# Four graph layers on eight cores: degrees and counts as ones columns of matmuls, H loaded early, weight splits and weighing moved

## The chip, the cores and the metric

One Trainium2 chip, all 8 of its cores, one batch element to a core; the cores don't talk to each other. The metric is device time in microseconds of the slowest core, as the median of the runs. On each core TensorE multiplies, VectorE, ScalarE and GpSimd work on tiles in SBUF, and SyncE issues all transfers. PSUM has eight banks of 512 fp32 columns.

## The reference, cut to what matters

With x of 1024x256 and adj of 1024x1024 to a core, `_ln` a normalization of each row, and every layer wrapped as `x = _ln(x + layer(x, adj))`:

```python
# L0
deg = sum(adj, -1); agg = adj @ x / max(deg, 1e-6); relu(concat([x, agg]) @ W.T)
# L1
Ah = adj + eye; dh = rsqrt(sum(Ah, -1)); relu((dh * Ah * dh.T) @ x @ kernel + bias)
# L2 (two hypergraph convolutions, layer norm with gamma and beta and relu between, plus x)
H = (adj != 0); w = adj[0, :]
Dn = 1 / (H @ w); Be = 1 / H.sum(0)        # 0 where the sum is 0
m = Be[:, None] * (H.T @ xw); out = Dn[:, None] * (H @ m) + b
# L3 (three plain layers)
x = relu(adj @ (x @ W1) + b1); x = relu(adj @ (x @ W2) + b2); adj @ (x @ W3) + b3
```

## The kernel before, in words

Every fp32 operand is split into a high part (fp32r) and a low part, the remainder: ScalarE casts the high part, VectorE subtracts it from the source, and a product is three matmuls (hi hi, lo hi, hi lo), or two with H, which is 0 or 1 and needs no low part. So each tile passes ScalarE, then VectorE, then TensorE. Rows of nodes are 8 tiles of 128 partitions; adj transposed is kept in A_hi and A_lo as 8 chunks of 1024 columns, loaded in halves h of 512 columns, in eight memory slots (four in `stage`, four in `spare`).

Each engine runs a program written out by hand; its instructions go strictly in the order written and wait on named semaphores (`Signal`), and a label such as ("L0", g) names one result in one PSUM bank. The order, and what the change touches:

- S0, XW, L0 (L576 on): x times the two weight halves of layer 0, then adjT chunks times S0. L0's first half goes chunk by chunk as they land; XW for groups 2 and 3 stands between the halves. `sum_adj` on GpSimd (L1453, L1456) adds up the chunks into `colsum`, and `degree` multiplies it by a column of ones (L561) for the row sums of adj. `beta_rows` makes a small product from a raw weight.
- Between the loads of the second half VectorE splits the chunk (L989), splits one weight (L1084, L1080) and marks the nonzeros of a chunk of the first half (`mark_low`, L1140); ScalarE sums the marks (L824, L846). `mark` (L1144) does the second half later. They give the counts Be.
- x1: VectorE scales and adds (L1118, L1129), takes statistics (L1033, L1043), ScalarE the root, VectorE inverts, GpSimd applies (L1465), ScalarE casts Q_hi (L749), VectorE makes Q_lo (L981). The diagonal of A gets the identity added on GpSimd (`add_identity`, L1478, L1482).
- U (x1 transposed times A with 1 on the diagonal), then L1, then x2 in pairs of tiles. Among these VectorE makes H (`make_h`, L1001) in 16 half chunks, loaded into five slots, and GpSimd multiplies each by row 0 of adj (`weigh`, L1504), which ScalarE sums (L869).
- T = H^T x2, edge tiles in four banks, two tiles e to a bank; Q is T times Be. Z = Q^T H^T with H^T made anew from A by `make_ht` (L1012) into a ring of three slots `ht`, matmuls on L681: chunk c = 8h + e is used by four 512-column matmuls of Z half h. Two steps of the next stage, ("h", 0) and ("h", 1), stand behind the third and the sixth chunk of the second half.
- h, hT, y (`rows_step`), T2, L2, then the three layers of L3, whose weights have long been split. `make_htl` (L1027) makes 256-column pieces of H^T for L2.

Of the kernel before, what the change touches and what calls it, by code (L numbers as in the profile page):

```python
# [35 lines left out]
HT_SLOTS = 3  # L36
NAT_SLOTS = [*range(SLOTS), 2 * SLOTS]
# [56 lines left out]
def job_labels():  # L94

    taken, ended = [], []

    def job(*labels):
        taken.extend(labels)
        ended.extend(labels)  # L100

    job(*(("S0", g) for g in PAIRS))
    job(("XW", 0), ("XW", 1), ("L0", 0), ("L0", 1), ("deg", 0), ("beta", 0))
    job(("XW", 2), ("XW", 3))
    taken += [("L0", 2), ("L0", 3), ("deg", 1)]
    ended += [("L0", 2), ("deg", 1), ("L0", 3)]
    taken += [*U_LABELS[:4], ("L1", 0), ("L1", 1)]
    ended += [*U_LABELS[:3], ("L1", 0), ("L1", 1), U_LABELS[3]]
    job(U_LABELS[4], ("L1", 2), ("L1", 3))
    job(*(("T", g) for g in PAIRS))  # L110
    taken += [("Z", h, f) for h in range(2) for f in range(FC)]
    ended += [("Z", 0, f) for f in range(FC)]
# [12 lines left out]
    job(*(("L2", g) for g in PAIRS))
    job(*(("V", h, f) for h in range(2) for f in range(FC)))
# [65 lines left out]
def build(nc, x, xT, adj, adjT, weights, rows, cols, eye, out):  # L192
    ctx = ExitStack()
    with ctx:
# [151 lines left out]
        def psum(label):  # L346
            return bank[place[label]]
# [1237 lines left out]
```

## Time and profile before

| | us |
|---|---|
| median of 3 runs | 281.01 (280.62 to 281.07) |
| profiled execution, span of the slowest core (core 1) | 280.0 |
| the same, spans of the other cores | 277.5 to 279.5 |
| TensorE busy | 252.2 (90%) |
| VectorE busy | 182.6 (65%) |
| ScalarE, GpSimd busy | 103.2, 90.8 |

The profiled execution has no time of its own beside its span; the median of the runs is 1.0 us above it, which is what lies around the span. How to read the rows: a slice is 7 us of the span; a busy share of an engine is an average over stages with different limits; the chain of work that ended last is followed back from the last instruction, so that its pieces, in order of time, are what set the end. Timeline rows give start and duration; matmuls overlap in the pipe, so it is the distance between their starts that counts.

### The profile page before, as it was taken

What the parts mean: (1) busy time and instruction counts of PE and PEld (TensorE: products, weight loads), DVE (VectorE), ACT (ScalarE), POOL (GpSimd) and SP (SyncE); (2) the same over time, 40 slices, a digit from 0 to 9 for tenths busy, and PEclk for the clock granted to TensorE, in tenths of its full rate; (3) what the DMA queues carried; (4) which work ended last, traced back from release to release, by engine and by line L of the source; (5) the groups of instructions that cost most, each with busy time, mean ns of one, the idle gap of its engine ahead of it and who ended that gap; (6) DMA issues with size and microseconds to landing.
All of it is one profiled execution on the core that took longest, in us unless ns stands there. A gap on an engine that the chain in (4) does not pass through costs nothing.

```text
span 280.0 us, 4283 instructions; the slowest of 8 cores (277.5 to 280.0 us)
## 1 busy us (share of the span) xinstructions
PE 252.2 (90%) x1608; PEld 231.0 (82%) x1608; DVE 182.6 (65%) x409; ACT 103.2 (37%) x235; POOL 90.8 (32%) x90
## 2 busy tenths in 40 slices
PE   3599974898898798799999999999999999999993
PEld 3599973887578697688889999998888988899993
DVE  2379999878899998777798608797604511132434
ACT  4385237618463336341355312311205712140000
POOL 0079991050874687600123312022740000000120
PEclk9999996699999799799999999999999999999999
DMA  6999992400048500000000000000000000000112
GB/s 154 218 225 265 298 250 101 138 0 2 0 107 163 146 1 0 2 0 0 0 4 0 2 1 2 0 2 0 0 0 2 0 0 2 0 0 2 39 40 75
DMA packets 9653, 15.69 MB, mean 56 GB/s; under 512 B 1056, under 2 KB 3744, under 8 KB 9632
## 3 DMA queue, kind: packets, MB, share of 16 engines
q1 hardware_dynamic: 9632, 15.41, 20.9%
q8 instruction: 13, 0.21, 0.3%
q14 instruction: 8, 0.07, 0.1%
HBM read 14.36 MB, written 1.05 MB: 55 GB/s over the span
## 4 chain that ended last, share of the span: by engine, by line
PE 57%; DVE 27%; ACT 4%; DMA 4%; issue 3%; POOL 2%; SPq 1%; DVEq 0%; POOLq 0%; ACTq 0%
PE bank L492 51%; PE bank L681 5%; DVE A_lo L989 5%; DVE slab L1001 4%; DVE P_lo L979 4%; DMA spare<-adjT_dram 4%; DVE stats L1033 2%; POOL xres L1465 2%; DVE W_lo L1084 2%; DVE y L1140 2%; DVE Q_lo L981 1%; PE bank L657 1%; ACT y L824 1%; DVE ytmp L1192 1%; DVE y L1118 1%
## 5 line engine op out<-in xcount | busy, mean ns | idle before, releaser
L1465 POOL TENSOR_SCALAR xres<-ytmp,negm,rstd 128x256 f32<-128x256 f32 x22 | 14.5, 668 | 89.7 <-DVE rstd L1057 89.7
L492 PE MATMUL bank<-A_hi,slab 128*128 128x512 f32 x128 | 39.7, 389 | 0.0
L492 PE MATMUL bank<-P_hi,slab 128*128 128x256 f32 x128 | 32.8, 294 | 3.5 <-DVE P_lo L979 3.5
L492 PE MATMUL bank<-P_lo,slab 128*128 128x256 f32 x128 | 32.4, 290 | 0.0
L492 PEld LDWEIGHTS bank<-P_hi,slab 128*128 128x128 f32 x128 | 25.6, 200 | 4.2 <-issue 4.2
L492 PE MATMUL bank<-W_hi,Q_hi 128*128 128x256 f32 x64 | 21.8, 341 | 7.4 <-DVE Q_lo L1092 4.5
L492 PEld LDWEIGHTS bank<-A_hi,slab 128*128 128x128 f32 x128 | 24.0, 188 | 4.9
L492 PE MATMUL bank<-P_hi,A_hi 128*128 128x256 f32 x64 | 20.2, 316 | 6.4 <-DVE A_lo L989 6.4
L492 PEld LDWEIGHTS bank<-P_lo,slab 128*128 128x128 f32 x128 | 25.7, 201 | 0.0
L770 ACT ACTIVATE std<-mv,eps 128x2 f32<-128x2 f32 (+2 forms) x24 | 7.1, 297 | 49.6 <-DVE mv L1043 49.6
L492 PE MATMUL bank<-A_lo,slab 128*128 128x512 f32 x64 | 24.9, 389 | 0.0
L492 PE MATMUL bank<-slab,A_hi 128*128 128x256 f32 x128 | 23.1, 283 | 0.0
L492 PEld LDWEIGHTS bank<-W_hi,Q_hi 128*128 128x128 f32 x64 | 14.5, 227 | 8.4 <-DVE Q_lo L1092 4.5
L979 DVE TENSOR_TENSOR slab<-ytmp,slab 128x512 fp32r<-128x512 f32 x8 | 5.5, 693 | 23.2 <-ACT slab L961 23.2
L492 PE MATMUL bank<-W_lo,Q_hi 128*128 128x256 f32 x64 | 20.3, 318 | 0.0
L492 PE MATMUL bank<-W_hi,Q_lo 128*128 128x256 f32 x64 | 20.3, 317 | 0.0
L492 PEld LDWEIGHTS bank<-slab,A_hi 128*128 128x128 f32 x128 | 20.0, 192 | 0.0
L492 PEld LDWEIGHTS bank<-P_hi,A_hi 128*128 128x128 f32 x64 | 13.3, 208 | 8.0 <-DVE A_lo L989 8.0
L492 PE MATMUL bank<-P_hi,A_lo 128*128 128x256 f32 x64 | 19.1, 299 | 0.0
L492 PE MATMUL bank<-P_lo,A_hi 128*128 128x256 f32 x64 | 19.1, 299 | 0.0
L492 PE MATMUL bank<-slab,A_lo 128*128 128x256 f32 x64 | 18.1, 283 | 0.0
L979 DVE TENSOR_TENSOR slab<-bank,slab 128x512 fp32r<-128x512 f32 x12 | 8.3, 692 | 14.9 <-ACT slab L749 14.9
(157 smaller groups left out, 719.8 us busy)
## 6 DMA issues: line engine op xcount, KB each, us to landing
stage<-adj_dram SPq DMA_DIRECT2D x13, 256.0 KB, 3.9
w_stage<-weights_dram SPq DMA_DIRECT2D x9, 256.0 KB, 9.6
spare<-adjT_dram SPq DMA_DIRECT2D x8, 256.0 KB, 9.5
stage<-adjT_dram SPq DMA_DIRECT2D x8, 256.0 KB, 9.0
xres<-x_dram SPq DMA_DIRECT2D x1, 1024.0 KB, 14.5
stage<-xT_dram SPq DMA_DIRECT2D x3, 256.0 KB, 8.5
stage_more<-adj_dram SPq DMA_DIRECT2D x3, 256.0 KB, 4.2
out_dram<-xres SPq DMA_DIRECT2D x3, 256.0 KB, 2.2
```

The source lines that it names most:

```text
L492: mm = nc.tensor.matmul(o, s, v, start=(start and i == 0), stop=(stop and i == len(passes) - 1), skip_group_check=True)
L657: mm = nc.tensor.transpose(psum(label)[:, P * j:P * (j + 1)], slot(t % SLOTS)[:, P * j:P * (j + 1)], eye_r[:].bitcast(F32))
L681: mm = nc.tensor.matmul(psum(("Z", h, f))[:], st[k], ht_slot(c), start=(e == 0 and k == 0), stop=(e == NT - 1 and k == 1), skip_group_chec ...
L770: nc.scalar.activation(std[:, i:i + len(norm[1])], v, ACT.Sqrt, bias=eps[:]).then_inc(std_ready.sem, std_ready.one(norm))
L824: nc.scalar.activation(low_marks(m), low_marks(m), ACT.Copy, accum_out=cnt[:, m:m + 1]).then_inc(low_counted.sem, low_counted.one(m))
L979: ins = nc.vector.tensor_tensor(lo_part, src, hi_part.bitcast(F32), ALU.subtract)
L989: nc.vector.tensor_tensor(adj_chunk(A_lo, h, m), slot(slot_of(J_ADJ(h, m))), adj_chunk(A_hi, h, m).bitcast(F32), ALU.subtract)\
L1001: nc.vector.tensor_scalar(slab[:, N * n + HALF * e:N * n + HALF * (e + 1)], slot(slot_of(J_NAT(n, e))), 0.0, None, ALU.not_equal)\
L1033: ins = nc.vector.bn_stats(stats[:, 6 * (stat_slot(norm) + k):6 * (stat_slot(norm) + k + 1)], src)
L1084: ins = nc.vector.tensor_tensor(W_lo[:, c + a:c + HALF], raw_weight(i)[:, a:HALF], W_hi[:, c + a:c + HALF].bitcast(F32), ALU.subtract)
L1140: nc.vector.tensor_scalar(low_marks(m), adj_chunk(A_hi, 0, m).bitcast(F32), 0.0, None, ALU.not_equal).then_inc(low_marked.sem, low_marked. ...
L1465: ins = nc.gpsimd.tensor_scalar(d, s, negm[:, i + k:i + k + 1], rstd[:, i + k:i + k + 1], ALU.add, ALU.mult)
```

## The change

What it does:

1. Degrees: P_hi gets two more columns of ones for each tile (`WIDE` = 258), set once by a memset. L0's passes with P_hi are 258 columns wide, so column 256 of a bank is the row sum of A; each of the eight L0 tiles now has a bank of its own. `sum_adj`, `degree` and the sums on ScalarE are gone. Degrees are read in three groups (`DEGREES`: tiles 0 to 3, 4 and 5, 6 and 7).
2. Counts: T does the same (`count_edges`), so that column 256 is the count of an edge; eight banks, one for each e; `invert_counts` for each pair of e. `mark_low` and `mark` are gone.
3. Memory: one ring of eight slots (`stage`, `RING`) serves all loads, H's half chunks too, whose first eight are asked for behind x, and `make_h` is spread over the x1 stage. `ht` has four slots. `w_row` and `diag_t` (the diagonal blocks of adj transposed, a new input) have memory of their own; the identity is added to `diag_t` on VectorE, and `diag_t` is loaded again later.
4. Weights: only that of L1 is split in L0; those of L2 (`W_LATE`) come through the ring and are split between x1 and U; those of L3 (`W_LAST`) are loaded into `w_row` and `diag_t` after the weighing and split behind the Z splits.
5. Weighing: eight VectorE instructions (`weigh`, with a sum over 1024 columns) behind the splits of T, in place of sixteen GpSimd and sixteen ScalarE ones.
6. XW for all groups ahead of L0; beta_rows between the Z halves; the restored diagonal's low part in the Z stage; 24 pieces of H^T for L2 ahead of T2's splits, where there were 14.

The core of the diff:

```diff
@@ job order on TensorE
-    job(("XW", 0), ("XW", 1), ("L0", 0), ("L0", 1), ("deg", 0), ("beta", 0))
-    job(("XW", 2), ("XW", 3))
+    at(0, *(("S0", g) for g in PAIRS))
+    at(4, *(("XW", g) for g in PAIRS))
+    at(0, *(("L0", t) for t in range(NT)))
@@ L0
-                        product(psum(label)[:, F * (i % 2):F * (i % 2 + 1)], (A_hi[:, a:a + P], A_lo[:, a:a + P]), nm(P_hi, P_lo, m),
-                                m == 0 and (i % 2 == 0 or h == 1), m == NT - 1, (bank_done, label) if done else None)
+                        product(psum(label)[:, 0:WIDE], (A_hi[:, a:a + P], A_lo[:, a:a + P]), with_ones(m),
+                                m == 0, m == NT - 1, (bank_done, label) if m == NT - 1 else None, psum(label)[:, 0:F])
@@ T
-            to_edges("T", range(NT))
+            count_edges(range(0, 4), range(0, 4))
+            count_edges(range(0, 4), range(4, 8))
+            count_edges(range(4, 6), range(0, 8))
+            count_edges(range(6, 8), range(0, 8))
@@ SyncE
             sp.dma_start(xres[:].rearrange("p (t c) -> p t c", t=NT), x.rearrange("(t p) c -> p t c", p=P)).then_inc(x_in, 16)
+            sp.dma_start(diag_t[:], adjD).then_inc(diag_in, 16)
+            load_weight(W_L1)
+            for n, e in NAT[:RING]:
+                load_adj(n, e)
             sp.dma_start(rows_sb[:], rows).then_inc(rows_in, 16)
             sp.dma_start(w_row[:], adj[0:1, :].broadcast_to([P, N])).then_inc(w_in, 16)
-            for n, e in NAT:
+            for n, e in NAT[RING:]:
                 load_adj(n, e)
+            for i in W_LATE:
+                load_late_weight(i)
+            sp.wait_ge(diag_split.sem, diag_split.at(1))
...
+            sp.dma_start(diag_t[:], adjD).then_inc(diag_in, 16)
+            sp.wait_ge(weighed, 1)
+            load_weight(W_L3)
+            load_weight(W_L3 + 1)
+            sp.wait_ge(back_split.sem, back_split.at(1))
+            load_weight(W_L3 + 2)
@@ VectorE, second half of L0
             for m in range(NT):
                 refill(1, m)
-                split_weight(W_ORDER[2 + m])
-                mark_low(m)
@@ VectorE, behind the last split of T
-            make_ht(7)
-            dve.wait_ge(weight_summed.sem, weight_summed.at(NAT[-1]))
-            link(nc.vector.tensor_tensor(dn[:], weight_of[:, 0:NT], weight_of[:, NT:2 * NT], ALU.add))
+            def weigh(n):
+                hits = slab[:, N * n:N * (n + 1)].bitcast(F32)
+                link(nc.vector.tensor_tensor_reduce(stage_pair(n), hits, w_row[:], 1.0, 0.0, ALU.mult, ALU.add, dn[:, n:n + 1]))
+            for n in range(NT):
+                weigh(n)
+                if n >= 4:
+                    make_ht(3 + n)
@@ VectorE, Z, behind the Z splits
+            for i in W_LAST:
+                split_weight(i)
             for c in range(NT + 4, 2 * NT - 2):
                 make_ht(c)
@@ GpSimd
-            for h, m in ADJ:
-                sum_adj(h, m)
-            add_identity(0)
```

Where the instructions stand. VectorE in the second half of L0, before (y is the memory of the marks, A_lo and W_lo the low parts):

```order
L989 TENSOR_TENSOR A_lo<-spare,A_hi 128x512 [waits adj_hi]
L1084 TENSOR_TENSOR W_lo<-w_stage,W_hi 128x512 [waits w_hi_done]
L1140 TENSOR_SCALAR y<-A_hi 128x512 [waits low_counted]
L989 TENSOR_TENSOR A_lo<-spare,A_hi 128x512 [waits adj_hi]
L1084 TENSOR_TENSOR W_lo<-w_stage,W_hi 128x512 [waits w_hi_done]
L1140 TENSOR_SCALAR y<-A_hi 128x512 [waits low_counted]
```

and now, with what follows up to the degrees:

```order
L999 TENSOR_TENSOR A_lo<-stage,A_hi 128x512 [waits adj_hi] x12
L1144 CAST eye_r<-ytmp 128x128 [waits const_in]
L1092 TENSOR_TENSOR W_lo<-ytmp,W_hi 128x512 [waits w_hi_done]
L1149 TENSOR_TENSOR diag_t<-diag_t,eye_r 128x1024 [waits diag_in,const_made]
L1011 TENSOR_SCALAR slab<-stage 128x512 [waits stage_full4]
L1011 TENSOR_SCALAR slab<-stage 128x512 [waits stage_full5]
L1011 TENSOR_SCALAR slab<-stage 128x512 [waits stage_full6]
L1011 TENSOR_SCALAR slab<-stage 128x512 [waits stage_full7]
L1073 COPY deg<-banks 128x4 [waits bank_done,x_in]
```

Seven weight splits and eight marks left the loop; one weight split, the diagonal and four H marks (slab) came in between it and the degrees.

VectorE around the last splits of T and the Z matmuls, before (ht is a chunk of H^T for Z):

```order
L981 SCALAR_TENSOR_TENSOR Q_lo<-bank,be,Q_hi 128x256 [waits hi_ready,be_ready]
L981 SCALAR_TENSOR_TENSOR Q_lo<-bank,be,Q_hi 128x256 [waits hi_ready]
L1012 TENSOR_SCALAR ht<-A_hi 128x512 [waits ht_used] x3
L1274 TENSOR_TENSOR dn<-weight_of 128x8 [waits weight_summed]
L1275 TENSOR_SCALAR rdeg<-dn 128x8 [waits dve_step]
```

and now, in the middle of that place, from the fourth of the eight weighings (each an ISA with a second one that stores the sum in dn) to the sixth:

```order
L1261 ISA stage,dn<-slab,w_row 128x1024 [waits dve_step]
L1261 ISA dn 128x1
L1261 ISA stage,dn<-slab,w_row 128x1024 [waits dve_step]
L1261 ISA dn 128x1
L1022 TENSOR_SCALAR ht<-A_hi 128x512 [waits ht_used,dve_step]
L1261 ISA stage,dn<-slab,w_row 128x1024
L1261 ISA dn 128x1
L1022 TENSOR_SCALAR ht<-A_hi 128x512 [waits ht_used,dve_step]
```

The block on VectorE that ends this place now, from H^T chunk 11 to chunk 13 (P_lo are the Z splits, W_lo the weights of L3):

```order
L1022 TENSOR_SCALAR ht<-A_hi 128x512 [waits bank_done]
L989 TENSOR_TENSOR P_lo<-banks,P_hi 128x4x128 [waits hi_ready] x2
L1092 TENSOR_TENSOR W_lo<-w_row,W_hi 128x512 [waits w_hi_done] x2
L1092 TENSOR_TENSOR W_lo<-diag_t,W_hi 128x512 [waits w_hi_done]
L1022 TENSOR_SCALAR ht<-A_hi 128x512 [waits ht_used] x2
```

Before, three chunks of H^T followed each other behind the last split of T; now the fifth weighing stands ahead of the first of them, and three weight splits ahead of chunks 12 and 13.

## Rows read from the trace of the kernel before

**Rows 1.** The page's slices of 7 us: busy tenths of TensorE, traffic in GB/s

```profile
PE   3599974898898798799999999999999999999993
...
GB/s 154 218 225 265 298 250 101 138 0 2 0 107 163 146 1 0 2 0 0 0 4 0 2 1 2 0 2 0 0 0 2 0 0 2 0 0 2 39 40 75
```

**Rows 2.** Chain that ended last, in order of time: start, us, engine and line

```profile
77.63 0.44 DVE Q_lo L981
...
136.00 1.81 PE bank L681 x8
...
162.29 113.32 PE bank L492 x752
```

**Rows 3.** Stretches: length, busy us of each engine, clock, DMA share, GB/s

```profile
43.60:52.20 8.60, 5.27 (x18) 4.09 (x19) 8.36 (x19) 7.91 (x20) 0.00 (x0) 0.50 0.37 109
...
78.40:115.20 36.80, 30.15 (x212) 28.25 (x212) 34.83 (x70) 16.96 (x47) 26.85 (x24) 0.95 0.34 79
```

**Rows 4.** VectorE's timeline in L0's second half: start, us, line, out<-in

```profile
38.79 1.78 DVE L989 TENSOR_TENSOR A_lo<-spare,A_hi 128x512 fp32r<-128x512 f32 x1
40.50 1.76 DVE L1084 TENSOR_TENSOR W_lo<-w_stage,W_hi 128x512 fp32r<-128x512 f32 x1
...
43.58 0.68 DVE L989 TENSOR_TENSOR A_lo<-spare,A_hi 128x512 fp32r<-128x512 f32 x1
44.18 0.68 DVE L1084 TENSOR_TENSOR W_lo<-w_stage,W_hi 128x512 fp32r<-128x512 f32 x1
```

**Rows 5.** GpSimd's timeline in the same stretch

```profile
33.93 6.09 POOL L1456 TENSOR_TENSOR colsum<-colsum,stage 128x512 f32<-128x512 f32 x4
```

**Rows 6.** Timeline in T: matmuls, and two chunks of H^T on VectorE

```profile
115.78 0.41 PE L492 MATMUL bank<-P_hi,slab 128*128 128x256 f32 x1
...
115.99 0.41 PE L492 MATMUL bank<-P_lo,slab 128*128 128x256 f32 x1
...
118.66 0.75 DVE L1012 TENSOR_SCALAR ht<-A_hi 128x512 fp32r<-128x512 f32 x2
118.72 0.28 PE L492 MATMUL bank<-P_hi,slab 128*128 128x256 f32 x1
...
118.84 0.28 PE L492 MATMUL bank<-P_lo,slab 128*128 128x256 f32 x1
```

**Rows 7.** Instructions on the tile colsum from 28 to 47 us

```profile
L561 PE MATMUL bank<-ones,colsum x8: 169/250/250, 33.5 to 34.2; 128*128 128x1 f32 x8
```

**Rows 8.** Timeline of all engines: the norm of x1's tiles 4 and 5

```profile
65.30 0.15 DVE L1066 COPY deg<-bank 128x4 f32<-128x4 f32 x1
...
66.33 0.86 DVE L1118 SCALAR_TENSOR_TENSOR y<-bank,rdeg,y 128x256 f32<-128x256 f32 x2
...
67.22 0.69 DVE L1129 SCALAR_TENSOR_TENSOR y<-y,xres 128x512 f32<-128x512 f32 x1
...
69.76 1.37 POOL L1465 TENSOR_SCALAR xres<-y,negm,rstd 128x256 f32<-128x256 f32 x2 [7.04 <-DVE rstd L1057]
...
71.22 0.91 ACT L749 ACTIVATE Q_hi<-xres,dh 128x256 fp32r<-128x256 f32 x2 [1.83 <-POOL xres L1465]
```

**Rows 9.** Tile stage, 40 to 105 us: its transfers of 256 KB

```profile
DMA to landing us min/median/max: 2.8/3.9/5.9
```

**Rows 10.** TensorE's timeline: the first matmul of L1 and of Z

```profile
84.75 0.39 PE L492 MATMUL bank<-W_hi,P_hi 128*128 128x256 f32 x1 [1.10 <-DVE P_lo L979]
...
120.39 0.40 PE L681 MATMUL bank<-ht,Q_hi 128*128 128x512 f32 x1
```

**Rows 11.** Groups by line and shape on VectorE: count, busy us, mean ns, idle

```profile
L1129 DVE SCALAR_TENSOR_TENSOR y<-y,xres 128x1024 f32<-128x1024 f32 x1 | 1.2, 1226 | 0.1
```

**Rows 12.** ScalarE's timeline: the read of a sum

```profile
80.92 0.19 ACT L869 ACTIVATION_READ_ACCUMULATOR spare<-spare 128x1 f32 x1
```

**Rows 13.** Timeline at the end of T2

```profile
174.78 3.69 DVE L981 SCALAR_TENSOR_TENSOR Q_lo<-bank,be,Q_hi 128x256 fp32r<-128x256 f32 x8
...
176.51 0.28 PE L492 MATMUL bank<-Q_hi,ht 128*128 128x256 f32 x1
```

More of the change, by code:

```diff
@@ L35 @@
 SLOTS = 4
-HT_SLOTS = 3
-NAT_SLOTS = [*range(SLOTS), 2 * SLOTS]
+RING = 8
+WIDE = F + 2
 WCH = 10
@@ L109, in job_labels, with at @@
[L109 to L112, printed above, removed]
+    def at(first, *labels):
+        opened.extend((label, (first + i) % 8) for i, label in enumerate(labels))
+    at(0, *(("S0", g) for g in PAIRS))
+    at(4, *(("XW", g) for g in PAIRS))
+    at(0, *(("L0", t) for t in range(NT)))
+    job(*(("S0", g) for g in PAIRS), *(("XW", g) for g in PAIRS), *(("L0", t) for t in range(NT)))
@@ L132, in job_labels @@
+    at(7, *ring)
+    at(0, *(("A3", g) for g in PAIRS))
     job(*(("A3", g) for g in PAIRS))
-    job(*(("L3", g) for g in PAIRS[:-1]), *(("L3 tile", t) for t in LAST))
-    return taken, ended
+    last = [*(("L3", g) for g in PAIRS[:-1]), *(("L3 tile", t) for t in LAST)]
+    at(4, *last)
+    job(*last)
+    return opened, ended
 def split_labels():
@@ L551, in spread_T @@
                             (bank_done, label) if m == NT - 1 else None)
-            def degree(h):
-                label = ("deg", h)
-                open_bank(label)
-                pe.wait_ge(adj_summed.sem, adj_summed.at((h, NT - 1)))
-                pe.wait_ge(const_made, 2)
-                for i in range(4):
-                    a = HALF * h + P * i
-                    mm = nc.tensor.matmul(psum(label)[:, i:i + 1], colsum[:, a:a + P], ones[:], start=True, stop=True)
-                mm.then_inc(bank_done.sem, bank_done.one(label))
             def beta_rows():
@@ L1156, in _, with make_some @@
+            made = iter(NAT)
+            def make_some(n):
+                for _ in range(n):
+                    make_h(*next(made))
+            make_some(4)
+            dve.wait_ge(x_in, 16)
+            degrees(DEGREES[0])
+            dve.wait_ge(deg_ready.sem, deg_ready.at(DEGREES[0]))
             x1_read(NORMS[0])
-            dve.wait_ge(x_in, 16)
             x1_sum(NORMS[0])
+            x1_read(NORMS[1])
             moments(NORMS[0])
+            invert_degrees(DEGREES[0])
+            x1_sum(NORMS[1])
@@ L1160, in _ @@
             invert(NORMS[0])
[L1162 to L1164 removed]
             diag(0)
+            moments(NORMS[1])
+            make_some(1)
+            invert(NORMS[1])
+            make_some(1)
             x1_split(NORMS[0])
[L1168 to L1170 removed]
```

646 lines of the change are left out of this document (290 added, 356 removed).

## The prediction

> **What bounds the kernel now.** I read the busy slices of the page first, then the chain of work that ended last in order of time, then the stretches by engine, then single instructions. The slices [rows 1] show TensorE at nine tenths from slice 17 on and ragged before it. The chain agrees: from 115.2 us it is TensorE without a break, from 162.29 to 275.6 us in one piece of 113.32 us [rows 2]. Nothing in that last part is shortened by this change, so all of its worth lies ahead of the marks 136.0 + 1.81 = 137.8 us, where the last Z matmul ends [rows 2]. Before 115 us VectorE is the engine that is full: 34.83 of 36.8 us between 78.4 and 115.2 us, with GpSimd at 26.85 [rows 3]. Two things fill it. It does side jobs (marking nonzeros for counts, splitting weights), and each of its operations takes longer while GpSimd runs: the A_lo split of 128x512 took 1.78 us with GpSimd in its sums (four in 6.09 us) and 0.68 us right after they had ended, and the operation behind it started 1.71 us after it (38.79 to 40.50) in the one case and 0.60 (43.58 to 44.18) in the other [rows 4, 5].
>
> **The change, part by part.** I follow the marks at which TensorE can go on, in us of the profiled execution.
>
> L0. The four GpSimd column sums per half go, and with them the slow form; in the second half of L0 each chunk costs VectorE one split, 8 x 0.6 = 4.8 us in all, where it had a split, a weight split and a mark, until 52.2 us; TensorE was busy 5.27 of the last 8.6 us of it, at half its clock [rows 3]. What is late next is TensorE: two XW groups (24 matmuls of 256 columns) now stand in front of the first L0 half. A 256-column matmul starts every 0.12 us at full clock and every 0.21 us at low [rows 6]. The first half ended at 33.5 us (its degree matmul starts there) [rows 7]; now 33.3 + 24 x 0.12 = 36.1, and the second half, 96 matmuls, 36.1 + 11.5 = 47.6 us. Two of three passes are now 258 columns wide: by ratio 0.001 us each, nothing; bound below, a rival above. Degree, beta and sum matmuls leave the path, under 1 us in all, already in this.
>
> Transfers. The x1 chain now stands behind four H marks on VectorE, so behind this traffic: 0.5 MB of weights, 1.05 xT, 4.2 adjT, 1.05 x, 0.5 diagonals, 0.26 of L1, 1.05 for four H chunks, 8.7 MB. The slices moved 154, 218, 225, 265, 298 and 250 GB/s in 7 us each [rows 1], 8.1 MB by 35 us: the fourth H chunk is in at about 37.3 us, and VectorE starts the degrees at 38.1. Later chunks have their memory free early, so I price them at nothing; if the queue is slower, every us goes onto the next paragraph.
>
> x1. One pair of tiles ran from the degree copy at 65.30, over the scaled read at 66.33, the sum at 67.22 and GpSimd at 69.76, to ScalarE at 71.22 [rows 8]; with two splits that is 7.0 us. The first two pairs interleave: 7.0 plus the second one's read and sum (0.82 + 1.44), the diagonal (0.7) and a mark that GpSimd holds (0.8) make 10.8. Then 7.0, then 7.0 with a second diagonal, 7.7: 38.1 + 10.8 + 7.0 + 7.7 = 63.6 us. TensorE is through the earlier U tiles at 47.6 + 54 x 0.227 = 59.9, or 61.8 with the wait for the second diagonal, so VectorE sets this. Before, the same split ended at 77.63 + 0.44 = 78.1 [rows 2].
>
> L1 and T. VectorE has four H marks left (1.3 us); the moved weight splits stand ahead of the U splits on both engines: 4 on ScalarE, the last of them on a transfer that can only be issued at about 62 us and takes 2.8 to 5.9, median 3.9 [rows 9]. So 62.0 + 3.9 + 0.6, then two U copies and splits: L1 starts at 68.5, where it was 84.75 [rows 10]. They cost about nothing, since TensorE has U work until 68.3. From there TensorE has no wait that I find: L1 2 x 1.45, rest of U 39 x 0.12, L1 2.9, T 128 x 0.12 = 15.4, in all 26 us, T ends at 94.5. The x2 norms, which TensorE waited for up to 2 us each, lie beside it, as make_h is gone from among them. Before, Z began at 120.39 [rows 10]: 25.9 us are won here.
>
> Z. Here most of a new cost falls due. The inverse counts are now made pair by pair after T: two small operations 0.4, two ScalarE copies 0.93, two splits 0.8 [rows 8], 2.15 us a pair from 91.6 on, with three chunks of H^T of 0.35 (two started within 0.75) [rows 6]: VectorE is free at 101.4, and TensorE already waits a little for chunk 6. Then five weighings stand ahead of chunk 7. The nearest row for one is the two-source operation of 128x1024, 1226 ns [rows 11]; the order shows a second instruction that stores the sum, for which ScalarE's 0.19 us read is nearest [rows 12]. I take 1.4 us with the semaphore between (bounds: 1.26, and 2.4 if it runs at half rate). Chunk 7 at 101.4 + 7.0 + 0.35 = 108.75, chunks 8 to 10 each 1.75 later, 114.0; four small links and the mask 1.0, the two diagonal subtractions 1.2, chunk 11, two Z splits: h can start at 117.8. Then VectorE waits for the third L3 weight: issued after the diagonals at 116.3, landed 119.6 (2.8 to 3.9), ScalarE 0.6, VectorE 0.6, chunk 12 at 121.2. TensorE meanwhile: the first h step 1.36 at full clock and 2.6 at low (after the stop that ended at 115.2 us it ran at 0.21 us a matmul, and at 0.12 by 118.72 [rows 6]), chunk 3 of the second half to 121.6, two chunks 1.8, second h step 1.36, two chunks 1.8: Z ends at 126.6 against 137.8. Of 25.9 us won, 14.7 are given back.
>
> Tail. Before T2's splits VectorE now makes 24 instead of 14 left chunks, 10 x 0.21, less 1.28 for the diagonals that left: about 1 us later, where the splits started at 174.78 and TensorE needed the first at 176.51 [rows 13]. Most of it fits; I charge 0.2.
>
> **A rule against the change.** A two-source operation on fp32 data in SBUF ran 1024 elements in 1226 ns [rows 11], the same per element as a plain subtraction; it stored no sum. The Trainium skill, page "Vector Engine (DVE) Microarchitecture Reference", section "Points that are easy to get wrong", says that this form "with two non-bf16 SBUF sources halves throughput", as both read ports are taken and none is left for the accumulator. For the form without a sum the trace disagrees; by that rule the sum would be 278.
>
> **Rivals.** (a) Weighing at half rate. For: the new instruction accumulates while reading two fp32 tiles; against: the 1226 ns row. Each weighing 1.0 us more, all eight ahead of chunk 12: +8, 278. (b) Transfers or norms later: if H chunks land 2 to 4 us late, the x1 chain and all behind it move, 272 to 275. For: SyncE's queue was late before too, GB/s fell to 101 when its waits held it [rows 1]; against: the first H loads now wait only for splits that are made before their turn comes. (c) The opposite: marks, links and the clock cost less, or the L3 weights are in before VectorE asks, 264 to 267. (d) Slower than before: the 258-column matmuls run at another rate. The 512-column form starts every 0.227 us (8 in 1.81) [rows 2]; were each of the 192 wide ones that slow, +0.108 us: L0 ends 13.8 us later, which hides some 3 us behind the x1 chain, and T 6.9 later: 10.6 + 6.9 on top of mine gives 287. It passes the old time from about 0.07 us a matmul. For: no row has this width; against: 256 and 512 scale with columns. (e) The change doesn't do what it says (VectorE still held by GpSimd in L0): nothing speaks for it, GpSimd has no work there; within (b).
>
> **How the numbers follow.** The span 280.0 less 11.2 plus 0.2 is 269.0; the median of the runs, 281.0, lies 1.0 above the span, so 270.0 us. Chances: 0.52 for mine (267 to 273), 0.23 (a), 0.12 (b), 0.09 (c), 0.04 (d). A range of 265.5 to 278.5 takes in mine, (a), (b) and part of (c). A measurement can tell 0.2%, 0.6 us, from no change. Faster 0.95, within 0.01, slower 0.04.
>
> **What would show it.** Right: GpSimd idle to about 44 us, A_lo splits at 0.6 to 0.7 us, Z beginning near 94.5 us, a TensorE stop of some 6 us before ht chunk 7, a second one before chunk 12 with VectorE waiting for ScalarE's last weight, and from there a chain of TensorE alone, about 149 us long. Wrong: weighings of over 2 us; 258-column matmuls that start over 0.13 us apart; TensorE waits for x2 splits in T; VectorE idle on stage transfers between 36 and 60 us; or no stop in Z at all.

## The result, and the profile after

| | us |
|---|---|
| forecast | 270.0 (265.5 to 278.5) |
| median after | 272.54 (271.52 to 273.6, 4 runs) |
| median before, same chip | 281.04 (280.62 to 282.33, 4 runs) |
| ratio | 0.9685, 95% interval 0.9651 to 0.9719 |
| profiled execution after: own time, span (core 0) | 271.52, 269.6 |

The kernel is 3.2% faster, inside the range and 2.5 us above the forecast. The ratios here and below are of undisturbed executions alone, while the medians below take in one slower execution each of weigh_early (270.03 us, the one its profile is of) and combined (286.26 us).

The page of the changed kernel, slices of 6.7 us [rows 1], shows TensorE broken in two places where it was ragged over seventeen slices: slices 7 and 8 (the start of x1), and slices 16 and 17 (the weighings). GpSimd is idle until slice 8.

```profile
PE   2899995499999995499999999999999999999993
...
POOL 0000000422024100001244210133900000000120
PEclk9999999689999999589999999999999999999998
...
GB/s 136 163 281 252 254 318 255 206 118 126 72 0 2 1 0 0 2 117 0 0 2 1 2 0 2 0 2 1 0 0 2 0 0 4 1 0 2 39 39 78
```

The chain that ended last, in order of time (start, us, what), has a transfer at its first break, where TensorE stood at L0's end, the norms of x1 behind it, TensorE alone through L1 and most of T, the splits of T's results, the weighings at the second break, and TensorE again [rows 2]. The last piece is 152.48 + 112.73, the same 113 us as before.

```profile
25.25 12.97 DMA ytmp<-weights_dram
39.51 1.22 DVE diag_t L1149
...
50.29 1.96 DVE Q_lo L991 x4
...
58.35 0.88 DVE Q_lo L991 x2
...
66.03 0.88 DVE Q_lo L991 x2
...
72.30 12.26 PE banks L521 x103
84.61 10.72 PE banks L521 x88
...
105.90 1.23 DVE stage L1261
107.17 1.23 DVE stage L1261
...
152.48 112.73 PE banks L521 x752
```

VectorE's timeline at the first break answers to [rows 4]: the splits of A are unhurried now, 1.35 us for two, and then VectorE stands 8.00 us for ScalarE's half of the L1 weight, which waited for that transfer. The degrees start at 41.99. This core is the last of the eight at that place: the others start the degrees between 37.72 and 41.09 us, and each starts Z 56.0 us after them.

```profile
29.42 1.35 DVE L999 TENSOR_TENSOR A_lo<-stage,A_hi 128x512 fp32r<-128x512 f32 x2 [0.99 <-ACT A_hi L792]
...
38.90 0.69 DVE L1092 TENSOR_TENSOR W_lo<-ytmp,W_hi 128x512 fp32r<-128x512 f32 x1 [8.00 <-ACT W_hi L818]
39.51 1.22 DVE L1149 TENSOR_TENSOR diag_t<-diag_t,eye_r 128x1024 f32<-128x1024 f32 x1
40.65 1.43 DVE L1011 TENSOR_SCALAR slab<-stage 128x512 fp32r<-128x512 f32 x4
41.99 0.16 DVE L1073 COPY deg<-banks 128x4 f32<-128x4 f32 x1
```

TensorE's timeline (start, us, line, out<-in, the wait ahead in brackets) shows both stops: its last L0 matmul at 43.58 and the first of U at 51.15, after 7.29 us; then ht chunk 7, after 5.50 us.

```profile
43.58 0.28 PE L521 MATMUL banks<-P_hi,A_lo 128*128 128x258 f32 x1
...
51.15 0.76 PE L521 MATMUL banks<-A_hi,Q_hi 128*128 128x512 f32 x1 [7.29 <-DVE Q_lo L991]
...
97.99 0.39 PE L713 MATMUL banks<-ht,Q_hi 128*128 128x512 f32 x1
...
105.64 0.40 PE L713 MATMUL banks<-ht,Q_lo 128*128 128x512 f32 x1
111.54 0.77 PE L713 MATMUL banks<-ht,Q_hi 128*128 128x512 f32 x1 [5.50 <-DVE ht L1022]
```

The stretches [rows 3] (columns: length, busy us of PE, PEld, DVE, ACT and POOL, clock, DMA share, GB/s): behind L0 TensorE is busy 1.31 of 8.6 us while the transfers run at 241 GB/s; in L1 and T it is busy throughout, with VectorE at 18.44 of 24.3 where it had been at 34.83 of 36.8; in the weighings it is busy 1.17 of 6.9 and the granted clock falls to a mean of 0.68; from 128.2 on it never stops.

```profile
43.60:52.20 8.60, 1.31 (x6) 0.95 (x5) 7.56 (x25) 2.40 (x6) 2.92 (x4) 0.81 0.85 241
71.00:95.30 24.30, 24.01 (x203) 23.64 (x202) 18.44 (x58) 6.21 (x17) 5.44 (x8) 1.00 0.00 1
104.40:111.30 6.90, 1.17 (x4) 0.68 (x4) 6.73 (x12) 0.00 (x0) 0.00 (x0) 0.68 0.00 0
128.20:265.20 137.00, 137.00 (x924) 126.34 (x923) 66.98 (x182) 38.74 (x79) 25.21 (x33) 1.00 0.02 7
```

### The profile page after: what moved, and what is told of

The parts are those of the page before. It is cut to its first block, busy times and chain, and to the rows that moved or that the text cites. A ratio compares the mean times of both kernels' runs of the same rounds, so it can differ in the third digit from the quotient of the medians.

```text
span 269.6 us, 4157 instructions; the slowest of 8 cores (265.5 to 269.6 us)
## 1 busy us (share of the span) xinstructions
PE 244.2 (91%) x1592; PEld 222.1 (82%) x1592; DVE 158.4 (59%) x422; ACT 83.2 (31%) x173; POOL 37.3 (14%) x54
## 4 chain that ended last, share of the span: by engine, by line
PE 61%; DVE 17%; DMA 12%; ACT 3%; issue 3%; POOL 2%; SPq 2%; ACTq 0%; POOLq 0%; DVEq 0%
PE banks L521 59%; DMA ytmp<-weights_dram 5%; DMA stage<-adjT_dram 3%; DVE stage L1261 3%; DMA stage<-xT_dram 3%; DVE Q_lo L991 3%; ACT Q_hi L783 2%; POOL xres L1453 2%; PE banks L713 1%; PE banks L689 1%; DVE stats L1041 1%; DVE y L1119 1%; DVE y L1130 1%; DMA diag_t<-weights_dram 1%; DVE slab L1011 1%
## 5 line engine op out<-in xcount | busy, mean ns | idle before, releaser
L521 PE MATMUL banks<-A_hi,slab 128*128 128x512 f32 x128 | 39.8, 389 | 0.0
L521 PE MATMUL banks<-P_hi,slab 128*128 128x258 f32 (+1 forms) x128 | 30.7, 282 | 0.0
L521 PE MATMUL banks<-P_lo,slab 128*128 128x256 f32 x128 | 30.6, 281 | 0.0
L521 PEld LDWEIGHTS banks<-A_hi,slab 128*128 128x128 f32 x128 | 24.0, 188 | 4.9
L521 PE MATMUL banks<-W_hi,Q_hi 128*128 128x256 f32 x64 | 20.3, 317 | 6.0 <-DVE Q_lo L1101 4.6
L521 PE MATMUL banks<-A_lo,slab 128*128 128x512 f32 x64 | 24.9, 389 | 0.0
L521 PEld LDWEIGHTS banks<-P_hi,slab 128*128 128x128 f32 x128 | 24.2, 189 | 0.2 <-issue 0.2
L521 PEld LDWEIGHTS banks<-P_lo,slab 128*128 128x128 f32 x128 | 24.0, 188 | 0.0
L521 PE MATMUL banks<-slab,A_hi 128*128 128x256 f32 x128 | 23.1, 283 | 0.0
L521 PEld LDWEIGHTS banks<-slab,A_hi 128*128 128x128 f32 x128 | 20.0, 192 | 0.0
L521 PEld LDWEIGHTS banks<-W_hi,Q_hi 128*128 128x128 f32 x64 | 13.1, 205 | 7.2 <-DVE Q_lo L1101 4.6
## 6 DMA issues: line engine op xcount, KB each, us to landing
rows_sb<-rows_dram SPq DMA_DIRECT2D x1, 640.0 KB, 11.2
```

What stands on the lines that cost most here:

```text
L521: mm = nc.tensor.matmul(to, s, v, start=(start and i == 0), stop=(stop and i == len(passes) - 1), skip_group_check=True)
```

## The experiments

Two questions. Where did the gain come from: GpSimd out of VectorE's way, or VectorE's own side jobs? And what do the two stops that remain cost? Each kernel is compared with the kernel before on the same chip, and times against the changed kernel go by the ratios (272.5 is 0.9685).

| run | median us | before | ratio (95%) | less than before, by the ratio |
|---|---|---|---|---|
| before_small_sums | 273.11 | 281.92 | 0.9689 (0.9662 to 0.9716) | 8.8 |
| before_small_side | 274.86 | 281.92 | 0.9753 (0.9735 to 0.977) | 7.0 |
| before_small_weigh | 274.43 | 281.92 | 0.9738 (0.9721 to 0.9756) | 7.4 |
| before_small_both | 266.15 | 281.79 | 0.9444 (0.9415 to 0.9472) | 15.7 |
| after_sums | 276.04 | 281.79 | 0.9814 (0.9778 to 0.9849) | 5.2 |
| l1w_late | 272.89 | 281.21 | 0.9696 (0.9661 to 0.973) | 8.5 |
| degrees_first | 269.97 | 281.21 | 0.9594 (0.9559 to 0.9628) | 11.4 |
| x_alone | 269.88 | 281.21 | 0.9582 (0.9543 to 0.962) | 11.8 |
| w3_late | 274.28 | 281.92 | 0.9745 (0.9723 to 0.9767) | 7.2 |
| weigh_early | 265.57 | 281.21 | 0.9429 (0.9394 to 0.9463) | 16.1 |
| combined | 263.30 | 281.79 | 0.9318 (0.928 to 0.9355) | 19.2 |
| combined2 | 262.31 | 281.79 | 0.9314 (0.9294 to 0.9333) | 19.3 |

**Where the gain comes from: L0.** The first edit makes GpSimd's part small, the second that of VectorE's side jobs.

```diff
-                    ins = nc.gpsimd.tensor_tensor(acc, acc, s, ALU.add)
+                    ins = nc.gpsimd.tensor_tensor(acc[:, 0:2], acc[:, 0:2], s[:, 0:2], ALU.add)
```

> The kernel before, with GpSimd's column sums of adj on 2 columns of each chunk instead of 512; all waits stay, and every other instruction keeps its size. The degrees are left wrong by this. Theory (contention): VectorE's A_lo and weight splits in L0 take 1.7 us each because GpSimd runs beside them, and 0.6 to 0.7 without it. Then the eight rounds of split, weight split and mark cost 1.8 us instead of 4.9 (three of them) and 1.6, TensorE has no waits left in L0, whose end moves from 52 to 47 or 48, and the time falls by 5 to 6 us, to 275. Rival (work): VectorE is held by the side jobs themselves, and GpSimd changes little: 280.

```diff
-                    ins = nc.vector.tensor_tensor(W_lo[:, c + a:c + HALF], raw_weight(i)[:, a:HALF], W_hi[:, c + a:c + HALF].bitcast(F32), ALU.subtract)
+                    z = HALF if i in (W_L0, W_L0 + 1) else 2
+                    ins = nc.vector.tensor_tensor(W_lo[:, c + a:c + z], raw_weight(i)[:, a:z], W_hi[:, c + a:c + z].bitcast(F32), ALU.subtract)
...
-                nc.vector.tensor_scalar(low_marks(m), adj_chunk(A_hi, 0, m).bitcast(F32), 0.0, None, ALU.not_equal).then_inc(low_marked.sem, low_marked.one(m))
+                nc.vector.tensor_scalar(low_marks(m)[:, 0:2], adj_chunk(A_hi, 0, m)[:, 0:2].bitcast(F32), 0.0, None, ALU.not_equal).then_inc(low_marked.sem, low_marked.one(m))
```

> The kernel before, with VectorE's side jobs in L0 made small: the low part of every later weight on 2 columns (those of W_L0 stay), the marks of adj's first half on 2 columns, and ScalarE's sums of these; low parts and counts are left wrong. GpSimd's sums stay. Both theories of the forecast need the chunk round on VectorE to be the limit. If it is, a round is 1.7 us for the split beside GpSimd and under 0.5 for the rest, L0 ends at 47 to 48 as TensorE's own work sets it, and the time falls by 5 to 6 us as well, to 275: then contention and side jobs are two halves of one cause, and taking away either one gives the whole gain in L0. Rival: even the small jobs wait, for weights or for ScalarE, and the gain is under 2 us, 279 to 280.

Both come out above the 5 to 6 us expected, at 8.8 and 7.0: either part alone, made small, relieves L0, since a round of three VectorE operations is long only when both are there. Without the sums the rounds go at 1.6 to 1.8 us, but for one of 3.8 beside `add_identity`, and the degrees are read at 43.2 instead of 52.16. VectorE's timeline of before_small_side says how GpSimd holds it. A subtraction of two columns took 1.25 us while GpSimd added, and 0.15 us at 33.93, in the 0.84 us in which GpSimd stood idle.

```profile
29.64 0.68 DVE L989 TENSOR_TENSOR A_lo<-spare,A_hi 128x512 fp32r<-128x512 f32 x1
30.25 1.25 DVE L1085 TENSOR_TENSOR W_lo<-w_stage,W_hi 128x2 fp32r<-128x2 f32 x1
31.41 0.16 DVE L1142 TENSOR_SCALAR y<-A_hi 128x2 f32<-128x2 f32 x1
31.48 0.68 DVE L989 TENSOR_TENSOR A_lo<-spare,A_hi 128x512 fp32r<-128x512 f32 x1
32.09 1.25 DVE L1085 TENSOR_TENSOR W_lo<-w_stage,W_hi 128x2 fp32r<-128x2 f32 x1
...
33.93 0.15 DVE L1085 TENSOR_TENSOR W_lo<-w_stage,W_hi 128x2 fp32r<-128x2 f32 x1
```

GpSimd's timeline of the same kernel:

```profile
28.15 5.17 POOL L1458 TENSOR_TENSOR colsum<-colsum,spare 128x512 f32<-128x512 f32 x3
34.16 1.27 POOL L1458 TENSOR_TENSOR colsum<-colsum,stage 128x512 f32<-128x512 f32 x1 [0.84 <-DMA stage<-adjT_dram]
```

So it is a wait, not a slower rate: GpSimd added 1.10 us to a subtraction of two columns (1.25 less 0.15) and the same to one of 512 (1.78 less 0.68 in [rows 4]). The marks of 128x512, which read one tile, were held too. VectorE's timeline of the kernel before has one beside the sums and one behind them, and ahead of these a P_lo split with one of its two inputs in PSUM, which kept its 0.68 us beside them:

```profile
19.55 0.68 DVE L979 TENSOR_TENSOR P_lo<-bank,P_hi 128x512 fp32r<-128x512 f32 x1
...
32.56 1.51 DVE L1140 TENSOR_SCALAR y<-A_hi 128x512 f32<-128x512 f32 x1
...
44.78 0.42 DVE L1140 TENSOR_SCALAR y<-A_hi 128x512 f32<-128x512 f32 x1
```

The marks of two columns took 0.16 us, but each came right behind a subtraction that had just waited, or in GpSimd's pause, so they say nothing against this. The Trainium skill, page "SBUF — State Buffer", section "Who interferes with whom", has this as an exclusive lock on ports that VectorE shares with GpSimd: a VectorE instruction with two SBUF inputs contends with a GpSimd instruction that reads SBUF, and so does one in a mode that uses both of VectorE's ports, which `tensor_scalar` can enter and where the one that comes second "fully blocks". The three rows agree.

**And in L1 and T.** GpSimd's products with row 0 of adj, on two columns:

```diff
-                nc.gpsimd.tensor_tensor(weighed_in(k), slab[:, N * n + HALF * e:N * n + HALF * (e + 1)].bitcast(F32), w_row[:, HALF * e:HALF * (e + 1)], ALU.mult)\
+                nc.gpsimd.tensor_tensor(weighed_in(k)[:, 0:2], slab[:, N * n + HALF * e:N * n + HALF * e + 2].bitcast(F32), w_row[:, HALF * e:HALF * e + 2], ALU.mult)\
```

> The kernel before, with GpSimd's sixteen products of H and row 0 of adj on 2 columns instead of 512; ScalarE still sums whole pieces. The node weights are left wrong by this. Theory: the same slowing of VectorE stands between 78 and 115 us: there the mark of an H chunk took 841 ns and a P_lo split of 128x256 976, where the changed kernel's P_lo split, with GpSimd idle, took 420. Some 13 x 0.4 + 8 x 0.5 us and more come off VectorE, and TensorE's waits in L1 and T, 10 us, shrink to under 4: Z starts at 112 to 115 instead of 120.4, and the time is 273 to 276. Rival: H's loads and ScalarE's sums, which stay, pace this stretch: under 2 us, 279 to 281.

It held: 7.4 us, and on the last core Z starts at 113.3 instead of 120.4. From L1's start to Z's the slowest core took 35.6 us before, 30.4 here and 25.7 in the changed kernel (medians of the eight cores 34.9, 27.8 and 25.7): GpSimd is the larger part of that gain. The rest goes with the marks and `make_h` that the change moved away, which no run isolates. The groups on VectorE from 78.4 to 115.2 us, first of the kernel before (count, busy us, mean ns, idle), then of before_small_weigh: a P_lo split falls from 976 to 418 ns and a mark from 841 to 420.

```profile
L1001 DVE TENSOR_SCALAR slab<-stage 128x512 fp32r<-128x512 f32 x13 | 10.5, 841 | 0.0
L979 DVE TENSOR_TENSOR P_lo<-xres,P_hi 128x256 fp32r<-128x256 f32 x8 | 7.5, 976 | 1.2 <-ACT P_hi L749 1.2
```

```profile
L1001 DVE TENSOR_SCALAR slab<-stage 128x512 fp32r<-128x512 f32 x12 | 4.9, 420 | 4.1 <-DMA stage<-adj_dram 4.1
L979 DVE TENSOR_TENSOR P_lo<-xres,P_hi 128x256 fp32r<-128x256 f32 x8 | 3.0, 418 | 1.2 <-ACT P_hi L749 1.2
```

Both GpSimd edits at once:

> The kernel before, with GpSimd's column sums and its products of H and row 0 of adj both on 2 columns; degrees and node weights are left wrong. Alone the first took 8.8 us off and the second 7.5. Theory: they slow two stretches one after the other, and the gains add up: 281.9 - 16.3 = 265.6, 7 us below the changed kernel, which took the same work off GpSimd but laid the weighing on VectorE at a place where TensorE waits for it. Rival: once L0 is short, transfers or ScalarE's sums pace the making of H, and together they give 11 to 12: 270.

15.7 us, against 16.3 from the single medians: they add up. This kernel, in which GpSimd's work is only made small, so that degrees and node weights come out wrong, is 2.5% below the changed kernel (0.9444 / 0.9685). The change has this gain and more, and gives some of it back.

**GpSimd put back.** Sixteen adds of 128x512 beside L0 in the changed kernel:

```diff
+            for k, (h, m) in enumerate(ADJ):
+                pool.wait_ge(adj_hi.sem, adj_hi.at((h, m)))
...
+                nc.gpsimd.tensor_tensor(acc, acc.bitcast(F32) if m else chunk_, chunk_, ALU.add).then_inc(summed, 1)
```

> The changed kernel with one thing put back: sixteen adds of 128x512 on GpSimd beside L0, as the kernel before had them, into memory that nobody reads. They wait for ScalarE's A_hi only and hold nobody but the first diagonal copy. The output is whole. Theory: in the changed kernel VectorE has one split a chunk in L0 and then stands idle for 8 us on a transfer until 38.9, so its splits may take 1.7 us without harm in the second half; in the first half, with S0's splits between, up to 2 us are lost at TensorE, and these end in the same wait: 0 to 1.5 us slower than the changed kernel's 272.5. Rival: contention alone made L0 long; then L0 ends near 48 to 52 again instead of 43.6, and the time is 277 to 281.

Theory and rival both missed. It is 3.6 us slower than the changed kernel, between the two. L0 did get long: seven splits of A fill 29.48 to 41.1, 1.66 us each, and L0's last matmul starts at 51.40 instead of 43.58. But of those 7.8 us the wait behind L0 swallows 4.4: it is 2.87 us now where it was 7.29. VectorE's timeline, and the first of U on TensorE's:

```profile
29.48 11.63 DVE L1001 TENSOR_TENSOR A_lo<-stage,A_hi 128x512 fp32r<-128x512 f32 x7
...
45.40 0.15 DVE L1075 COPY deg<-banks 128x4 f32<-128x4 f32 x1
...
54.55 0.76 PE L522 MATMUL banks<-A_hi,Q_hi 128*128 128x512 f32 x1 [2.87 <-DVE Q_lo L993]
```

**The first stop.** The L1 weight's split moved behind x1, on ScalarE and VectorE:

```diff
-            split_weight(W_L1)
             dve.wait_ge(const_made, 3)
...
             make_some(4)
+            split_weight(W_L1)
             for i in W_LATE:
```

> The changed kernel with one thing moved: ScalarE and VectorE split the weight of L1 behind the x1 stage instead of ahead of it; no transfer is moved. VectorE waited 8.0 us for that split, until 38.9. Theory A: the transfer of this weight alone held the x1 stage; without it VectorE goes on at about 37 (the diagonals, issued 0.6 us ahead of it) and the four H marks, so the degrees start at 38 to 39 instead of 42.0 and the time falls by 3 to 4 us, to 269. Theory B: all transfers of that stretch share the same traffic and come in together; the diagonals land at 36.9, the four H chunks at 39 to 40, so VectorE only changes what it waits for, the degrees start near 40.3 and the time falls by 1.5 to 2 us, to 270.7.

Nothing measurable is gained (0.9696 against 0.9685), so both theories missed in size; of the cause theory B is borne out. VectorE waits for other transfers of the same traffic, one after the other. On core 0, shown here, the degrees start 1.1 us sooner than on core 0 of the changed kernel, at 40.89, but the cores of one execution differ by more than that: over all eight they start at 38.8 to 41.8 (median 40.9), in the changed kernel at 37.7 to 42.0 (median 39.5). So they start no sooner.

```profile
37.24 1.22 DVE L1148 TENSOR_TENSOR diag_t<-diag_t,eye_r 128x1024 f32<-128x1024 f32 x1 [5.71 <-DMA diag_t<-adjD_dram]
38.42 0.43 DVE L1011 TENSOR_SCALAR slab<-stage 128x512 fp32r<-128x512 f32 x1
39.26 0.43 DVE L1011 TENSOR_SCALAR slab<-stage 128x512 fp32r<-128x512 f32 x1 [0.41 <-DMA stage<-adj_dram]
```

Next, the degrees ahead of everything that is not needed for them, the wait for x behind them, and the L1 weight's split behind x1 as in l1w_late:

```diff
-            make_some(4)
-            dve.wait_ge(x_in, 16)
             degrees(DEGREES[0])
...
+            x1_read(NORMS[1])
+            dve.wait_ge(x_in, 16)
             x1_sum(NORMS[0])
...
             moments(NORMS[1])
+            add_diag()
...
+            make_some(2)
```

> As the kernel with the late L1 weight, and besides the identity add and the four H marks ahead of the degrees go behind them, into gaps of the x1 norms; again no transfer is moved. Of the transfers only x, issued at 24.2 and in at 35.2, is then needed at the start of x1. Theory: the x1 stage hangs on what stands ahead of it in VectorE's order. The degrees start at 31, the first sum at 35.3 and the first Q_lo near 44 instead of 50.3; TensorE waits 1 to 2 us behind L0 instead of 7.6, L1 starts near 66.5 instead of 72.3, and the time falls to 266 to 267. Rival: the x1 stage is bound by its own chain and by L0's end, so that TensorE starts sooner but waits between the pairs, and L1 starts at 69 to 70: 269 to 270.

On core 0 the degrees start at 32.18 and the wait of 7.29 us is gone, but the time falls by 2.6 us, not 6: TensorE now waits inside x1 and for the first U split, 1.40, 1.88 and 2.40 us from start to start, and works at the pace of the norms. Behind the last of these waits its matmuls of 256 columns started 0.21 us apart until 69.9, where they start every 0.12 otherwise. On the last of the eight cores L1 starts at 68.8 instead of 72.3 and Z at 96.0 instead of 98.0 (on core 0 at 66.58 and 93.8). The rival was nearer.

> As the kernel with the degrees first, and SyncE issues the H loads only when x and the diagonals are in. Theory: x (1 MB, issued at 24.2, landed 35.2) was slow because the H loads issued from 28 on took part of the traffic of some 300 GB/s; alone x and diagonals, 1.5 MB, and the L1 weight need some 6 us, so x lands at 31 to 32, the first Q_lo comes 3 us sooner than in the kernel with the degrees first, but L0's end at 43.6 then is the limit: TensorE waits under 1 us there, and the time is 1 to 2 us lower than that kernel's. Rival: x lands at 34 to 35 all the same, as it waits behind the adjT chunks ahead of it in the queues, the H chunks come 5 us later, marks of H hold the later pairs of x1, and the time is the same or 1 to 3 us higher than that kernel's.

```diff
             load_weight(W_L1)
+            sp.wait_ge(x_in, 16)
+            sp.wait_ge(diag_in, 16)
```

The same time (0.9582 against 0.9594). With the degrees first, VectorE's last wait there is for TensorE's first four L0 tiles (2.91 us, until 32.18, in degrees_first), not for x, so the time can't tell what the loads of H took from x. The traces can: x (1 MB) took 9.5 to 11.7 us from issue to landing on the eight cores of x_alone, and landed at 32.0 to 34.7. With the loads of H behind it, it took 10.4 to 13.1 in degrees_first and 9.5 to 11.3 in the changed kernel. So these loads cost x nothing that stands clear of the spread, and the theory that x alone would land at 31 to 32 missed.

**The second stop.** The weighings spread out:

```diff
-            for n in range(NT):
-                weigh(n)
...
             for g in PAIRS[1:]:
                 invert_counts(g)
+                weigh(4 + g)
                 edges("T", (2 * g, 2 * g + 1))
```

> The changed kernel with its eight weighings taken out of the block behind T's splits: one goes into the norm of x1's last pair, one behind the U splits, one ahead of x2's last split, one behind the beta columns, and four, one a pair, between the inverse counts and the splits of T. Theory: the block is what stops TensorE from 105.6 to 111.5 us and lets its clock fall, and the time is the position of the block, not VectorE's sum of work. Then ht chunk 7 is made near 107 us at the latest (four pairs, each 0.4 us later, 104.6 + 1.6 + 0.4), the stop of 5.9 us shrinks to under 2, the L3 weights land ahead of the Z splits, and Z ends near 121.5 instead of 128.2: 266.0 us, 6 to 7 below the changed kernel's 272.5. Rival: the work is only moved, TensorE waits for x2's splits in T instead (T ends 2 to 4 us later than 98.0) and for the pairs of T; then Z ends near 126 and the time is 270 to 272.

It held: 7.0 us less than the changed kernel (7.2 by the ratios), the largest gain of a single edit to it. A weighing of 1.2 us between the inverse counts and the splits made a pair only 0.26 us longer (splits 2.64 us apart, 2.38 before), as VectorE stood there 0.91 us for ScalarE anyway. From the degrees to Z's end it takes 79.5 to 80.9 us on the eight cores, where the changed kernel took 86.2 to 86.7. VectorE's timeline of core 0 (span 262.2 us); chunk 7 is among the four of 105.89, and Z ends at 120.9. In the stretch 104.4 to 111.3 TensorE is now busy 5.57 us, at full clock.

```profile
102.46 0.88 DVE L991 SCALAR_TENSOR_TENSOR Q_lo<-banks,be,Q_hi 128x256 fp32r<-128x256 f32 x2
...
103.85 1.20 DVE L1178 CUSTOM_DVE_ANT_0 stage<-slab,w_row 128x1024 f32<-128x1024 f32 x1
104.98 0.08 DVE L1178 DVE_READ_ACCUMULATOR2_ANT dn<- 128x1 f32 x1
105.10 0.88 DVE L991 SCALAR_TENSOR_TENSOR Q_lo<-banks,be,Q_hi 128x256 fp32r<-128x256 f32 x2
105.89 1.42 DVE L1022 TENSOR_SCALAR ht<-A_hi 128x512 fp32r<-128x512 f32 x4
```

The splits of the L3 weights, which I had forecast as a stop of their own:

```diff
-            for i in W_LAST:
-                split_weight(i)
             for c in range(NT + 4, 2 * NT - 2):
...
             for s in range(EARLY_H, STEPS):
+                if s == EARLY_H + 2:
+                    for i in W_LAST:
+                        split_weight(i)
```

> The changed kernel with the splits of the three L3 weights on ScalarE and VectorE two row steps behind Z instead of among its last chunks of H^T; no transfer is moved. The forecast had them as a second stop of TensorE. The trace of the changed kernel shows only 0.5 us of waiting left there, as the first row step starts at 120.1 and covers VectorE's wait. So 0.3 to 1 us less, 272. Rival: the splits on VectorE (1.9 us) and its wait (0.55) did hold chunks 12 and 13 and the row steps behind them, 2.5 us on the path: 270.

Both missed, in sign: 0.6% slower than the changed kernel. Z took 29.8 us instead of 30.2, but in the row steps VectorE is on TensorE's path, and three splits there (134.10 to 136.36 on VectorE's timeline) make TensorE wait 1.60 us for the Q_lo split behind them (last line, TensorE's timeline).

```profile
134.10 1.74 DVE L1093 TENSOR_TENSOR W_lo<-w_row,W_hi 128x512 fp32r<-128x512 f32 x2 [0.35 <-ACT W_hi L818]
135.76 0.68 DVE L1093 TENSOR_TENSOR W_lo<-diag_t,W_hi 128x512 fp32r<-128x512 f32 x1
...
138.35 0.39 PE L521 MATMUL banks<-W_hi,Q_hi 128*128 128x256 f32 x1 [1.60 <-DVE Q_lo L990]
```

**Together.** degrees_first and weigh_early in one kernel:

> The changed kernel with both edits that helped: degrees ahead of H's first marks and of the L1 weight's split (2.6 us alone), and the weighings spread out (7.0 alone). They stand in different stretches, so they should add up: 272.5 - 9.6 = 263. Rival: H's marks and a weighing share the gaps of the x1 norms, VectorE is then late for x2's splits in T, and half of the smaller gain is lost: 264.5.

263.3 us, as expected; two stretches, two gains (2.6 + 7.0 = 9.6; by the ratios 10.3). Its chain ends with the same 112.73 us of TensorE, which now starts at 143.88 instead of 152.48.

```profile
143.88 112.73 PE banks L521 x752
```

> As the combined kernel, and the late weights are no longer split between x1 and U: those of h's product go behind the U splits, those of y's behind the splits of Z's first half. Theory: with the degrees first TensorE waited 2.1 to 2.4 us for the first U split behind these four weight splits, of which ScalarE and VectorE each make some 2.5 to 3 us and the last waits for its transfer; without them that wait is under 1 us, T ends 1.5 us sooner, and Z, which was short of VectorE's time near its middle, loses some of it: 261.5 to 262.5. Rival: the wait is filled by the U copies themselves and the 1.7 us of splits in Z are on the path: same as the combined kernel or 1 us slower, 263 to 264.

The late weights' splits moved away: 0.9314 against 0.9318, no difference. The wait ahead of L1, 2.40 us from start to start in combined, went, but one of 1.76 us came ahead of Z's first matmuls, for Q_lo. Either kernel is 3.8% faster than the changed one.

## Why the prediction was right, and where it was not

By the marks of the forecast, on core 0 of the profiled execution, the slowest of the eight:

| step | forecast | measured |
|---|---|---|
| L0 ends | 47.6 | 43.7 |
| degrees start on VectorE | 38.1 | 42.0 |
| from there to x1's last split | 25.5 | 24.9 |
| L1 starts | 68.5 | 72.3 |
| L1, U and T | 26 | 25.7 |
| Z starts | 94.5 | 98.0 |
| VectorE free behind T | 101.4 | 104.6 |
| one weighing | 1.4 | 1.27 |
| ht chunk 7 made | 108.75 | 111.3 |
| Z ends | 126.6 | 128.2 |
| behind Z | 142.4 | 141.4 |

- **What bounds it: right.** All but 0.8 us of the gain lies ahead of Z's end, and the tail is TensorE alone in both kernels. (In the slices of [rows 1] nine tenths begin with slice 18, not 17.)
- **Contention: right in L0, too narrow.** The forecast named GpSimd as one of two things that fill VectorE before 115 us, but used it only in L0 (with four column sums a half, where there were eight chunks) and credited L1 and T to make_h having gone from there. before_small_weigh shows 7.4 us for GpSimd alone in that second stretch. The sum didn't suffer, as it took L1 and T at TensorE's own pace, 26 us, and that was measured.
- **L0: the mechanism right, the mark 3.9 us late.** The first half plus two XW groups was priced as 33.3 + 2.9; TensorE was through it at about 32.2 (43.7 less 11.5). In the old 33.5 TensorE had waited 0.88 and 1.98 us for VectorE's Q_lo splits and run at 0.21 us a matmul until 19.6; in the changed kernel it ran at 0.12 from about 11.2 on. It changed nothing, as x1 was later than L0's end by either count.
- **Transfers: this step failed.** "The fourth H chunk is in at about 37.3 us, and VectorE starts the degrees at 38.1" held on four of the eight cores (37.7 to 38.6) and not on the slowest, which sets the time. On core 7 that chunk landed at about 37.1 and the degrees started at 37.72. On core 0 it was issued at about 32.3, took 8.7 us and landed at about 41.0, and the degrees started at 41.99, 3.9 us late. The sum of bytes took 250 GB/s from one core's trace and left out how much later another core is served. It also left out that the split of the L1 weight, landed at 38.22, stands ahead of the degrees with the diagonal and four marks behind it, 3.1 us of VectorE's work. l1w_late shows that this weight alone is not the cause: without it the degrees start no sooner. Rival (b) is what happened here, at 3.9 us, and its 272 to 275 holds the result.
- **x1: right.** 7.0 and 7.7 for the later pairs were measured as 7.0 (52.17 to 59.15) and 7.7; the first two took 10.2 for 10.8.
- **L1 and T: right**, and with them the width of 258: these matmuls take 281 to 283 ns in the page's groups and start 0.12 us apart like those of 256. Rival (d) falls.
- **The stop at the weighings: right in kind, place and size** (5.9 us from start to start; forecast "some 6"). A weighing took 1.27 us from start to start, two instructions of 1.22 and 0.08, at the low bound of 1.26. Rival (a) falls: with two fp32 inputs in SBUF and a sum it took what the 1226 ns of [rows 11] give without a sum. The Trainium skill, page "Vector Engine (DVE) Microarchitecture Reference", section "Points that are easy to get wrong", states for the instruction form `S2S2D2_STT` that two non-bf16 sources in SBUF halve its throughput. The weighing shows in the trace as CUSTOM_DVE_ANT_0, and no row tells whether it is of that form; at 1.22 us for 1024 elements nothing was halved in it.
- **The second stop: wrong.** VectorE waited for the third L3 weight, 0.55 us, but TensorE only about 0.5 us for chunk 12, as the first row step, from 120.1, covered the rest. And w3_late shows that moving these splits is no gain at all.
- **Tail: right in kind**, 1.0 us shorter where 0.2 was charged as a loss.
- **The sum.** On core 0: degrees +3.9, x1 -0.6, L1's start +0.5, T -0.3, from Z's start until VectorE is free -0.3, the weighings -0.7, from there to Z's end -0.9, tail -1.0: 269.0 becomes 269.6. The errors cancelled in part, and that is luck: the late degrees alone would have made the span 272.9. The rest of the 2.5 us is that the profiled execution took 1.9 us beside its span, not 1.0, and that the median lies 1.0 above it.

## What to carry to other kernels

Taking work off GpSimd can be worth more than the work moved where VectorE reads from SBUF beside it: here two-input subtractions and one-input marks were held alike, and splits with an input in PSUM were not. Look for such groups in every stretch, not only in the one that the chain names. Work that goes to the engine that hands TensorE its tiles should be spread into that engine's waits for its neighbours (0.9 us each here): the same eight weighings cost 7.0 us as a block. And of a wait on a transfer ask what else is in the same traffic and what the next wait would be; removing the named one may gain nothing, and removing it all only up to the next chain (2.6 of 7.3 us here). Where transfers set a mark, read it on all cores: in one execution it lay 4.3 us apart between the first and the last, more than the effect that l1w_late was after.

## What the runs showed of the hardware

- A VectorE subtraction of 128x2 took 1.25 us beside GpSimd's adds and 0.15 us in their pause, one of 128x512 took 1.78 and 0.68: 1.10 us more at either size. A mark of 128x512 with one SBUF input took 1.51 and 0.42.
- A transfer of 256 KB took 12.97 us from issue to landing, though 1 MB issued 1.1 us ahead of it took 11.0 and chunks issued 2.7 us behind it 10.9: they landed within 4 us of each other, 35.2 to 38.9. What the weight would take alone at that place was not measured. The 1 MB took 9.5 to 11.7 us on the eight cores of x_alone, where no load of H followed until it was in, and 9.5 to 13.1 in the two runs where they followed at once.
- From 111.5 to 113.5 us, right after the stop of 5.9 us, TensorE's granted clock was 0.50, its level of 1.2 GHz, and four matmuls of 512 columns started 0.43 to 0.56 us apart where others start every 0.23: the stop costs more than its own length, by 0.9 us in these four alone, as I had charged. The mean clock of the run is 0.964 on this core, and 0.983 to 1.0 on the cores of the combined kernel, where TensorE never stood for over 2.7 us from 40 us on (read on its slowest core).
